# Zeros and scatters in smaller pieces, and the near bias of one-head tiles on VectorE in units 3 to 11

## What was changed

The nine stores of zeros on ScalarE's queue become schedule items, three after v0 and the other six among the transposes of the batches. The routing steps go to steps 0 to 5. One scatter is issued a step, in steps 8 to 71, instead of two a step in steps 12 to 43. The expert stage starts at step 80 in place of 78, with its first loads at step 77 in place of 60. The store of a batch's sum to z_d becomes an item of its own, four steps later. The bias load of a unit also waits for the maxima of the unit before the last. In units 3 to 11 TensorE leaves the bias products out of one-head tiles, and VectorE adds the bias in PSUM ahead of the maximum.

```diff
-FFN_AT, FFN_STEP = 3 * NK + 6, 11
+FFN_AT, FFN_STEP = 3 * NK + 8, 11
+ADDED = range(3, 12)
...
+    zeros = [("Z", i) for i in range(NZ)]
...
-    its.extend([("M", "v0"), ("D", "v0")])
+    its.extend([("M", "v0"), ("D", "v0")] + zeros[0:3])
...
+    zeros = zeros[3:]
     for c in range(1, B):
-        its.extend([("LB", c), ("M", f"xT{c}"), ("D", f"xT{c}"), ("GT", c)])
+        its.extend([("LB", c), ("M", f"xT{c}"), ("D", f"xT{c}"), ("GT", c)] + zeros[c - 1:c])
...
-    route = {1: 0, 3: 1, 5: 2, 7: 3, 9: 4, 11: 5}
+    route = {i: i for i in range(6)}
...
+            due.append((p + 4, ("ZS", u // 2 - 1)))
...
-        if 12 <= p < 44:
-            its.append(("SC", p - 12))
-        if p == 58:
+        if 8 <= p < 8 + 2 * NT:
+            its.append(("SC", p - 8))
+        if p == FFN_AT - 4:
             its.append(("W2",))
-        if p == 60:
+        if p == FFN_AT - 3:
             its.extend([("FX", 0)] + [("FL", i) for i in range(NW)])
...
+                    after(sp, s_reduced, NK * (u - 1))
                     for a in range(A):
                         sp.dma_start(bias_s[u % 2][C * a:C * a + C].rearrange("p w g -> p (w g)"), bias_rows(u % 2, a)).then_inc(bias_in[u % 2], 16)
...
-                    t = x_[1]
-                    if t == 0:
+                    t, k = divmod(x_[1], 2)
+                    if x_[1] == 0:
...
-                    for k in range(2):
-                        nc.gpsimd.indirect_dma_start(...)
+                    nc.gpsimd.indirect_dma_start(...)
...
 def reduce_max(u, k):
...
                 dve.wait_ge(s_filled, s + 1)
+                if len(gs_) == 1 and u in ADDED:
+                    dve.wait_ge(bias_in[u % 2], 64 * (u // 2 + 1))
+                    adds[0] += 1
+                    nc.vector.tensor_tensor(S[s % NS][:, n - WIN:n], S[s % NS][:, n - WIN:n], bias_s[u % 2][:, :, 2 * j + gs_[0]], ALU.add).then_inc(badded, 1)
+                    dve.wait_ge(badded, adds[0])
...
 def scores(u, k):
...
+                added = u in ADDED and not two
                 for o, g in enumerate(gs_):
                     for a in range(A):
-                        mm(..., start=(o == 0), stop=False, skip_group_check=True)
+                        last = mm(..., start=(o == 0), stop=added, skip_group_check=True)
+                if added:
+                    last.then_inc(s_filled, 1)
+                    return
```

More of the change, by code:

```diff
@@ L312, in layer_kernel @@
         near_out, band_in, bandT_ready, rv_done = [sem(f"near_out{i}") for i in range(2)], sem("band_in"), sem("bandT_ready"), sem("rv_done")
-        nchain, rs_ready, rb_ready, cx_free = sem("nchain"), sem("rs_ready"), sem("rb_ready"), sem("cx_free")
+        badded, nchain, rs_ready, rb_ready, cx_free = sem("badded"), sem("nchain"), sem("rs_ready"), sem("rb_ready"), sem("cx_free")
         xb_in, gat_in, z_ready, zchain, out_done = sem("xb_in"), sem("gat_in"), sem("z_ready"), sem("zchain"), sem("out_done")
@@ L423, in _ @@
                     sp.dma_start(xnT[:, :], xnT_d[b]).then_inc(xnT_in, 16)
+                elif x_[0] == "ZS":
+                    b = x_[1]
+                    sp.wait_ge(z_ready, b + 1)
+                    sp.dma_start(z_d[b].rearrange("p (t d) -> p t d", t=NI), xb[:, :, :]).then_inc(z_out, 16)
                 elif x_[0] == "W2":
@@ L430, in _ @@
                     if head == "o":
[L431 to L434, removed]
+                        if n == B - 1:
+                            sp.wait_ge(z_ready, B)
                             sp.dma_start(out_v[n], xb[:, :, :]).then_inc(out_done, 16)
@@ L546, in _ @@
                         pool.wait_ge(zeroed, 16 * NZ)
-                    for k in range(2):
-                        nc.gpsimd.indirect_dma_start(out=xg_d, out_offset=bass.IndirectOffsetOnAxis(ap=slot_i[:, k, t:t + 1], axis=0),
-                                                     in_=xn_all[:, t, :], in_offset=None).then_inc(scattered, 16)
+                    nc.gpsimd.indirect_dma_start(out=xg_d, out_offset=bass.IndirectOffsetOnAxis(ap=slot_i[:, k, t:t + 1], axis=0),
+                                                 in_=xn_all[:, t, :], in_offset=None).then_inc(scattered, 16)
                 elif x_[0] == "FL":
@@ L569, in _ @@
             act.wait_ge(consts, 16 * len(loads))
[L570 to L573, removed]
             for x_ in items:
-                if x_[0] == "D":
+                if x_[0] == "Z":
+                    i = x_[1]
+                    act.wait_ge(zero_ready, 1)
+                    nc.scalar.dma_start(xg_d.rearrange("(p r) d -> p (r d)", p=128)[:, 1024 * i:1024 * i + 1024],
+                                        band[:, :, :].rearrange("p r g -> p (r g)")).then_inc(zeroed, 16)
+                elif x_[0] == "D":
                     name = x_[1]
@@ L761, in route @@
                     TS(be_i[0:1, :], be[0:1], 4.0, None, ALU.mult).then_inc(routed, 1)
+            adds = [0]
             def reduce_max(u, k):
@@ L960, in scores @@
                 m, two = S[s % NS], len(gs_) == 2
+                added = u in ADDED and not two
                 for o, g in enumerate(gs_):
                     for a in range(A):
-                        mm(m[C * a:C * a + C, 256 * o:256 * o + n], qst[i][0:KS, 2 * a + g, C * j:C * j + C], kst[i][0:KS, 2 * a + g, 0:n],
-                           start=(o == 0), stop=False, skip_group_check=True)
+                        last = mm(m[C * a:C * a + C, 256 * o:256 * o + n], qst[i][0:KS, 2 * a + g, C * j:C * j + C], kst[i][0:KS, 2 * a + g, 0:n],
+                                  start=(o == 0), stop=added, skip_group_check=True)
+                if added:
+                    last.then_inc(s_filled, 1)
+                    return
                 w = min(n, WIN)
```

## What the kernel has to compute

```python
xn = layernorm(x)                                   # (8, 512, 128)
q, k, v = heads(xn @ w_q.T), heads(xn @ w_k.T), heads(xn @ w_v.T)
q, k = rotary(q) / sqrt(8), rotary(k)
rel = rel_emb[clip(pos[None] - pos[:, None], -32, 32) + 32]      # (512, 512, 8)
scores = q @ k.T + einsum('bhqd,qkd->bhqk', q, rel)
attn = softmax(where(causal, scores, -1e18))
ctx = attn @ v + einsum('bhqk,qkd->bhqd', attn, rel)
P = softmax(xn @ Wg); mask = top2(P); P_norm = P * mask / (sum(P * mask) + 1e-9)
y = sum_e P_norm[e] * (gelu(xn @ W1[e] + b1[e]) @ W2[e] + b2[e])
out = x + concat(ctx) @ w_o.T + y
```

## Where the time went without the edit

| what | before |
|---|---|
| median of 3 runs | 869.46 us (868.2 to 870.03) |
| the profiled execution | 861.41 us, span 859.6 us |
| TensorE busy | 612.1 us (71%) |
| VectorE busy | 523.6 us (61%) |
| ScalarE busy | 444.0 us (52%) |
| GpSimd busy | 324.8 us (38%) |
| granted TensorE clock, mean | 0.875 |
| DMA moved | 143.62 MB |

### Its profile

How to read it: one execution, slowest core, us unless ns; L and a number is a source line. 1 busy time by engine, 2 the same in 40 slices (tenths; PEclk the granted TensorE clock), 3 DMA queues, 4 the chain that set the end, 5 groups by cost and what they waited for, 6 DMA issues and landing times. The chain is left out here.

```text
span 859.6 us, 25574 instructions
## 1 busy us (share of the span) xinstructions
PE 612.1 (71%) x10380; PEld 447.2 (52%) x10380; DVE 523.6 (61%) x1199; ACT 444.0 (52%) x1410; POOL 324.8 (38%) x311
## 2 busy tenths in 40 slices
PE   0467585802887878888885887878888887677763
PEld 0354363401665657765664655766557655444442
DVE  1454977703766555666643666456575777789982
ACT  0122264501677667766564665666657655455550
POOL 1450387776221261214411125321250416636430
PEclk9866688955999999999898999999999888879876
DMA  7687129736579576776746867768574777778822
GB/s 264 257 200 192 44 82 209 184 106 201 130 196 199 141 185 154 220 177 166 170 132 153 163 154 154 200 185 189 152 187 123 186 143 182 207 176 206 192 70 54
DMA packets 206533, 143.62 MB, mean 167 GB/s; under 512 B 142992, under 2 KB 181008, under 8 KB 204112
## 3 DMA queue, kind: packets, MB, share of 16 engines
q1 hardware_dynamic: 194336, 103.62, 50.4%
q0 software_dynamic: 9776, 31.81, 13.4%
q10 hardware_dynamic: 2304, 6.55, 2.2%
HBM read 90.82 MB, written 53.28 MB: 168 GB/s over the span
## 5 line engine op out<-in xcount | busy, mean ns | idle before, releaser
L637 ACT ACTIVATE P<-S,nmax 128x160 f32<-128x160 f32 (+15 forms) x512 | 246.6, 487 | 281.5 <-DVE nmax L768 189.1
L963 PE MATMUL S<-kst,qst 72*32 72x32 bf16 (+15 forms) x2048 | 148.1, 307 | 115.8 <-ACT P L637 110.7
L789 DVE STREAM_TRANSPOSE PT<-P 128x320 f32<-128x320 f32 (+11 forms) x384 | 207.0, 539 | 13.0 <-ACT P L637 10.7
L971 PE MATMUL S<-bias_s,id_s 128*32 128x64 f32 (+1 forms) x3072 | 194.0, 327 | 2.0 <-issue 1.9
L768 DVE TENSOR_REDUCE nmax<-S 128x1 f32<-128x288 f32 (+7 forms) x256 | 139.9, 546 | 51.5 <-PE S L971 49.2
L963 PEld LDWEIGHTS S<-kst,qst 72*32 72x32 bf16 x2048 | 57.6, 102 | 209.1 <-ACT P L637 170.2
L555 POOL DMA_INDIRECT ffn<-in_w1x,widx x71 | 67.6, 952 | 248.8 <-DVE ffn L848 241.7
L971 PEld LDWEIGHTS S<-bias_s,id_s 128*32 128x32 f32 x3072 | 106.7, 120 | 13.7 <-issue 3.7
L616 ACT ACTIVATE ffn<-M,ffn 128x128 f32<-128x128 f32 x284 | 81.2, 369 | 45.6 <-PE M L944 41.9
L637 ACT ACTIVATION_READ_ACCUMULATOR P<-S,nmax 128x1 f32 x512 | 100.7, 197 | 0.0
L944 PE MATMUL M<-w_s,ffn 128*128 x568 | 80.0, 292 | 28.0 <-ACTq L619 27.7
(11 more groups left out here) (122 smaller groups left out, 612.0 us busy)
## 6 DMA issues: line engine op xcount, KB each, us to landing
bias_s<-bias_d SPq DMA_DIRECT2D x64, 264.0 KB
near_d<-P SPq DMA_DIRECT2D x128, 128.0 KB
qst<-part_q SPq DMA_DIRECT2D x48, 192.0 KB
kst<-part_k SPq DMA_DIRECT2D x48, 192.0 KB
bias_d<-qr_s SPq DMA_DIRECT2D x16, 528.0 KB
band<-near_d SPq DMA_DIRECT2D x64, 128.0 KB
xg_d<-band ACTq DMA_DIRECT2D x9, 512.0 KB, 8.7
ffn<-xg_d SPq DMA_DIRECT2D x18, 256.0 KB, 6.4
```

Source lines behind the costliest of these rows:

```text
L637: ins = nc.scalar.activation(P[Q % 2][:, base:base + n], S[s % NS][:, 256 * o:256 * o + n], ACT.Exp, bias=nmax[:, s % NS, g:g + 1], accum_ ...
L789: nc.vector.transpose(dst, src).then_inc(t_done, 1)
L963: mm(m[C * a:C * a + C, 256 * o:256 * o + n], qst[i][0:KS, 2 * a + g, C * j:C * j + C], kst[i][0:KS, 2 * a + g, 0:n], start=(o == 0), stop ...
L971: last = mm(dst, id_s[:, C * a:C * a + C], near, start=False, stop=True, skip_group_check=True)
```

## Expected

It took GpSimd's scatters to set the pace before the first expert block and TensorE to be the fuller engine in units 3 to 11. With 4 us for moved collisions, 869.5 - 18 - 17 + 4 gives 838 us, range 818 to 860.

## On the chip

Change in run time: +1.4%.

| what | before | after |
|---|---|---|
| median | 868.83 us (865.09 to 870.03, 4 runs) | 880.05 us (878.2 to 881.32, 4 runs) |
| ratio of the times | 1 | 1.0135, 95% interval 1.0098 to 1.0172 |
| the profiled execution | 861.41 us, span 859.6 us | 878.2 us, span 876.4 us |
| granted TensorE clock, mean | 0.875 | 0.831 |

The kernel became slower by 1.35%. Busy time over the whole span hides it; marks in the two traces show it. VectorE takes the reciprocal of a unit's row sums once a unit, at step 24u + 6, so those records are a clock for the schedule. First the kernel before, at steps 78 and 294.

What follows compares the result with a forecast made beforehand.

Steps and rivals of the forecast that it cites:

- The step that failed: Units 3 to 11, one-head tiles: VectorE stays below TensorE, so perhaps 0.12 us a tile comes through, about 17 us.
- TensorE's side of the sum: Units 3 to 11: four bias products leaving each of 144 one-head tiles cost 0.22 us, with weight loads about 0.35 us.
- The price of the add: Units 3 to 11, one-head tiles: VectorE gains a 128x64 add, estimated at 0.25 us, and a wait of 0.1 us.
- The named way to slower: Scores to maximum: the added link costs 0.3 us a tile, 43 us, against smaller gain; near 880 us, slower 0.08.
- the ring: Three score buffers in one-head tiles: the add between scores and maximum lengthens their cycle by 0.3 us a tile, 43 us.
- The first part: Before the first expert block: one scatter a step lets vz through in time; step 80 near 222 us, gain 18 us.
- The zeros: Zero stores move from 12 us into the stack loads, DMA engines 0.97 busy; counted as nothing, despite the lighter start.

## Looking back

### Why the prediction was wrong

The forecast was 838 us, within 818 to 860, and faster with a chance of 0.88. The kernel took 880.05 us, and 868.83 us before: slower by 1.35%, with an interval of 0.98 to 1.72%.

**The main cause.** In units 3 to 11 the change puts an add that holds VectorE for about 0.27 us on each of 144 one-head tiles, and between the expert bursts VectorE already worked mostly without a gap: maximum, transpose, next maximum, 1.15 us a tile at 512 columns. With the add that period is 1.47 us. Without the bias part, the other changes kept, the kernel took 849.64 us: the bias part costs 30.4 us, 0.21 us for each of the 144 tiles. The rest is hidden in tiles in which VectorE waits anyway; in the trace of before, 24 of the 144 maxima waited for scores.

**The step that failed** is "VectorE stays below TensorE, so perhaps 0.12 us a tile comes through". It was read from windows of 20 us in which TensorE was busy for 17 us and VectorE for 10 to 13 us. Those windows hold two regimes. In an expert burst TensorE works and VectorE stands idle: over the stretch it waited 101 us for the products of the experts, up to 9.6 us at a time. Between bursts VectorE is nearly full, and TensorE waits about 0.5 us a tile for a score buffer. The one-head tiles whose bias moved lie between the bursts too, and the add is paid there: 0.21 us a tile was lost, where the forecast had 0.12 us a tile gained. The timeline of three consecutive tiles in the trace of before would have shown it. The Trainium skill, Perfetto Trace Analysis, section Optimization Strategy, says that in kernels with several regimes the most contended engine changes over time, and has the gaps looked for within the timestamps of one regime; this case agrees, with 1.15 us of back-to-back VectorE work in a stretch where its share was 60%.

**TensorE's side of the sum was zero.** The forecast took 0.35 us a tile off TensorE and let a third of it through. It priced four matmul records as the four products of a tile, 0.22 us; each product leaves two records, so by its own row the matmuls of a tile are 0.44 us. The slip didn't matter, as none of it reached the time. With the bias of these tiles added by nobody, the kernel took 852.09 us, and 849.64 us with TensorE adding it: this relief of TensorE, with the lower clock that came with it, is worth nothing here. With TensorE making the products and VectorE adding as well, it took 879.27 us, as the changed kernel does.

**The price of the add was about right.** The forecast had 0.25 us and a wait of 0.1 us; the trace has an add of 234 ns at the median and 0.27 us until the maximum starts, which itself takes 692 ns in place of 667 at 512 columns. The Trainium skill, VectorE: DVE Perf Modes, section The TRN2 errata — SBUF-src ops pay a fixed extra latency per instruction, has (N + 151) / 0.96 ns for an fp32 addition of two tensors and reports it as checked at 512 and 2048 columns. The estimate from it for 64 columns is 224 ns; the shortest add in this trace took 224 ns.

**The named way to slower** hit the time, 880 us, by luck. Its own sum doesn't come to 880: 43 us on 869.5 us would need a gain of 32 us ahead of it, and it spoke of a gain smaller than 18 us. Its mechanism isn't what the runs show either. It had the add lengthen the ring of three score buffers. An addition of the same size placed behind the maximum, where no score, maximum or exponential waits for it, and with VectorE waiting for its end, brought 881.4 us against 852.09 us without any add. Without that wait it brought 869.7 us, as the transpose then starts 0.18 us behind the addition's start and not 0.31 us. The period of a tile at 512 columns goes with it: 1.16 us without an add, 1.34 us with the addition, 1.47 us with addition and wait, and 1.47 us in the changed kernel. So the loss follows the time for which VectorE is held, wherever in the tile that is. As 13 of those 144 additions took 0.8 to 2.6 us, a small share of the ring isn't excluded. The gain ahead of the stretch, which this way to slower had shrunk, was there in full.

**The first part, 18 us from smaller pieces, held in size and partly in cause.** With the bias part taken out, the kernel was 17.3 us faster than before, and in the changed kernel the first expert products came at 220.77 us, where 222 was forecast. But the gain up to step 78, just before the first experts, was 21.4 us and has two sources. The wait for vz, the masked values that GpSimd makes behind the scatters, fell from 27.2 to 3.3 us, and the one for the first expert rows rose from 10.2 to 16.9 us. Between steps 54 and 78 the kernel gained 12.3 us, where these two waits alone would give 17.2; the rest wasn't traced. The last scatter ended at 198.0 us, where the forecast had 203, but the loads behind it left only at 208.69 us, as SyncE was issuing other transfers from 202.79 to 208.59 us. The zeros, which were counted as nothing, brought the larger part of the remaining 9.1 us: before, ScalarE spent 11.49 us, up to 23.6 us, on issuing the nine stores ahead of its first copy. The activation of the first values now starts at 21.77 us in place of 31.73, the first maximum at 63.06 in place of 73.85. That was attributed by the traces alone; the zeros weren't run apart from the scatters and the routing. In the traces, 8.2 us of the 21.4 are lost again between steps 78 and 294 even without the bias part. As the profiled executions lie 7.4 us below the median before and 3.4 us above it in the kernel without the bias part, it stays open how much of this is real.

**TensorE's clock** doesn't explain the loss. It was granted 0.87 in the changed stretch and 0.96 before, but 0.94 and 0.89 gave the same 470 us without an add, and 0.91 and 0.87 the same 498 us with it. Each time the lower clock came with fewer products, so this shows the two together to be worth nothing, and not each by itself.

### What to carry to other kernels

Before work is moved from one engine to another, look at a few consecutive tiles in the timeline of the receiving engine, in the very stretch where the work lands: if its records follow each other without idle time, most of what is added is paid (here 0.21 us a tile of an add of 0.27 us), however low its share over the stage. Price the relief of the giving engine by leaving the work out altogether; here that one run would have shown that there was nothing to gain. Long issue sequences that nobody needs yet, such as zero fills, seem better placed behind the first work of the engine that issues them (this rests on the traces alone), and long runs of scatters need gaps for what queues behind them.

### What the runs showed of the hardware

- In this kernel a VectorE transpose that needn't wait for the addition before it starts before that one ends: 0.18 us behind the start of a 0.25 us addition, and 0.31 us with a semaphore wait between them. With such an addition behind each of 144 maxima, the wait alone took the kernel from 869.7 to 881.4 us, 0.08 us a tile. The Trainium skill, VectorE: DVE Perf Modes, section The DRAIN you can't avoid, states of a chain of 8 copies that a semaphore after each costs nothing extra. That is a chain of copies; between the addition and the transpose of this kernel the wait costs.
- Fewer products lowered the clock that TensorE was granted. With 1152 matmul records of the bias left out and the stretch equally long (470 us), it fell from 0.94 to 0.89, and TensorE's busy time fell only from 387.65 to 373.67 us. With the same products put back beside VectorE's add, it rose from 0.87 to 0.91 in an equal stretch (498 us).
